# Filter, attention and experts in one kernel: loads issued earlier, two sequences staggered, a wider window in the sum

## The diff under test

Seven edits in the stages from the filter to the sum.

- Filter and inverse DFT: the filter's big tile A is two tiles that outlive it. While the last group is solved, the inverse DFT's first two tables and four of five groups of spectra are loaded into the second tile; a third chunk buffer reorders the last chunks. The inverse DFT keeps the first pair's tokens in SBUF, loads attention's weights and clears attention's tiles into the first tile.
- Products with even and odd weights (`turned_times`) take 64 rows of weights and data, where they took 128 with zeros in half of the weights.
- Sequence 0's output projection and first norm are done in the last steps of the softmax loop; behind it the two sequences are staggered.
- The recurrence takes chunks in pairs; each chunk's 128-row product over 512 columns is two 64-row products over 256 columns.
- The slot plan and the clearing of rows are done at the end of attention.
- Token rows and gates for the sum are loaded in the experts' stage, behind the loads of the first 12 slots.
- The sum has four reply buffers, with no load of tokens or gates.

```diff
@@ orthogonal_filter, sync: at group NGRP - 2, chunk CL - 1
+                            sp.dma_start(late["tab"][:, 0], idft[0]).then_inc(early_in, 16)
+                            for k in range(NGRP - 1):
+                                sp.dma_start(late["zf"][:, k], filtered[k].rearrange("f (c n) -> f c n", c=2)
+                                             ).then_inc(early_in, 16)
+                            sp.dma_start(late["tab"][:, 1], idft[1]).then_inc(early_in, 16)
@@ inverse_dft, tensor
-            pe.wait_ge(once_in, 32)
+            pe.wait_ge(early_in, 16 * (NGRP + 1))
...
+                        if i == 0 and half == 0 and n == 2 * NGRP - 2:
+                            pe.wait_ge(zf_in, 16)
@@ inverse_dft, sync: in the loop over 8 tiles
+                if i == 3:
+                    sp.dma_start(ahead["W"], packed).then_inc(weights_in, 16)
...
@@ inverse_dft, vector and scalar
+            for name in ("BD", "v", "rv", "negm"):
+                dve.memset(ahead[name], 0.0).then_inc(blank, 1)
...
+                act.activation(ahead["t"][:, :, i, :], tok[:, j, 0:2 * C].rearrange("p (q c) -> p q c", q=2),
+                               ACT.Copy).then_inc(kept, 1)
@@ attention, tensor
             def turned_times(q, xT, name, r, n, sem, cols=slice(0, P)):
                 w = PACK[name + "eo"[r]]
-                pe.matmul(bank(q, n), W[:, w.start + cols.start:w.start + cols.stop],
-                          xT[:, q].rearrange("p a t -> p (a t)"), start=True, stop=True).then_inc(SQ[q][sem], 1)
+                half = slice(C * r, C * r + C)
+                pe.matmul(bank(q, n), W[half, w.start + cols.start:w.start + cols.stop],
+                          xT[half, q].rearrange("p a t -> p (a t)"), start=True, stop=True).then_inc(SQ[q][sem], 1)
...
+                    if u in AHEAD_AT:                      # u = 26 to 29
+                        ahead(b, AHEAD_AT[u])
+                    if u == 2 * NC + LAG - 1:
+                        wait_apart(pe, SQ[0]["pr_ready"], b + 1, G["apart"])
+                        turn_one(b, 0, pr, 0, "prt_ps")
...
-                turn(b, pr, 0, "pr_ready", "prt_ps")
...
+                turned_times(0, prT, "rq", 0, 2, "rec_ps")
+                turned_times(0, prT, "rq", 1, 3, "rec_ps")
...
+                turn_one(b, 1, o, 0, "ot_ps")
+                turned_times(0, prT, "rk", 0, 1, "rec_ps")
+                turned_times(0, prT, "rk", 1, 0, "rec_ps")
+                pe.wait_ge(SQ[1]["oT_ready"], b + 1)
+                times(1, oT, "o", 1, "ao_ps")
...
-                            pe.matmul(bank(q, c % 2), tile_of(q, 1, c), BD[:, q, c].rearrange("p h t -> p (h t)"),
-                                      start=True, stop=True).then_inc(S["ia_ps"], 1)
+                            for r in range(2):
+                                half = slice(2 * HP * r, 2 * HP * (r + 1))
+                                last = pe.matmul(bank(q, r)[:, c % 2 * 2 * P:(c % 2 + 1) * 2 * P], tile_of(q, 1, c)[half],
+                                                 BD[half, q, c, 2 * r:2 * r + 2, :].rearrange("p h t -> p (h t)"),
+                                                 start=True, stop=True)
@@ attention, vector: in the softmax loop, at u = 31 and 34
+                    if u == AHEAD_VARIANCE:
+                        dve.wait_ge(G["ao_read"], 2 * b + 2)
+                        variance(0, x)
+                    if u == AHEAD_NORM:
+                        normed(0, pr, 5 * b + 3, "ln1").then_inc(SQ[0]["pr_ready"], 1)
@@ experts, sync
+            loads(0)
+            for b in range(B):
+                sp.dma_start(kept_rows[:, b], tile_rows(tokens1[b + 2])).then_inc(S["kept"], 16)
+                sp.dma_start(kept_gates[:, b], tile_rows(choice_gate[b + 2])).then_inc(S["kept"], 16)
+            with sp.Fori(1, SLOTS // UNROLL) as i:
+                loads(i)
@@ combine, sync
+            for b in range(B):
+                if b >= WINDOW:                            # WINDOW = 4
+                    sp.wait_ge(ready, b - WINDOW + 1)
+                sp.dma_start(got[:, b % WINDOW].rearrange("p i c d -> p i (c d)"),
+                             returned[PIX * TOPK * b:PIX * TOPK * (b + 1), :].rearrange(
+                                 "(p i c) d -> p i (c d)", p=P, c=TOPK)).then_inc(in_done[b % WINDOW], 16)
```

More of the change, by code:

```diff
@@ L283, in chunk_events @@
 def chunk_events(s):
+    last = NGRP - 1
+    if s == SLOT_LAST - 1:
+        yield "make", 0, ("H", last, 0)
+        yield "make", 2, ("H", last, 1)
+        return
+    if s == SLOT_LAST:
+        yield "make", 1, ("H", last, 2)
+        yield "use", 0, ("H", last, 0)
+        yield "make", 0, ("H", last, 3)
+        for c in range(1, CL):
+            yield "use", (0, 2, 1, 0)[c], ("H", last, c)
+        return
     chunks = chunk_order(s)
@@ L887, in _ @@
         def _(sp):
[L888 to L895, removed]
+            sp.dma_start(zf[:, NGRP - 1], filtered[NGRP - 1].rearrange("f (c n) -> f c n", c=2)).then_inc(zf_in, 16)
@@ new lines, in _ @@
+            sp.dma_start(bias_b[:], bias.partition_broadcast(P)).then_inc(bias_in, 16)
+            for i in range(PT):
+                j = i % 2
+                if i >= 2:
+                    sp.wait_ge(added, 2 * i - 2)
+                    sp.dma_start(tab[:, j], idft[i]).then_inc(tab_in[j], 16)
+                sp.dma_start(xt[:, j], base[i * P:(i + 1) * P, :]).then_inc(xt_in[j], 16)
+                if i == 3:
+                    sp.dma_start(ahead["W"], packed).then_inc(weights_in, 16)
+                    sp.dma_start(ahead["PB"], biases).then_inc(weights_in, 16)
+                    sp.dma_start(ahead["F2"], f2).then_inc(weights_in, 16)
+                if i == 4:
+                    sp.dma_start(ahead["R"], rows.partition_broadcast(P)).then_inc(weights_in, 16)
+                    sp.dma_start(ahead["K"], masks).then_inc(weights_in, 16)
@@ L897, in _ @@
+            sp.wait_ge(weights_in, 16 * 5)
         @block.tensor
         def _(pe):
-            pe.wait_ge(once_in, 32)
[L900 to L909, removed]
+            pe.wait_ge(early_in, 16 * (NGRP + 1))
@@ new lines, in _ @@
+            for i in range(PT):
+                j = i % 2
+                if i >= 2:
+                    pe.wait_ge(tab_in[j], 16 * (i // 2))
+                    pe.wait_ge(added, 2 * i - 2)
+                for half in range(2):
+                    for n in range(NGRP * 2):
+                        if i == 0 and half == 0 and n == 2 * NGRP - 2:
+                            pe.wait_ge(zf_in, 16)
+                        last = pe.matmul(ps[:, 2 * j + half, :], tab[:, j, n, :],
+                                         zf[:, n // 2, n % 2, half * BANK:(half + 1) * BANK],
+                                         start=n == 0, stop=n == NGRP * 2 - 1)
+                    last.then_inc(conv, 1)
@@ L911, in _ @@
         @block.gpsimd
         def _(pool):
[L913 to L918, removed]
+            pool.wait_ge(bias_in, 16)
+            for i in range(PT):
+                pool.wait_ge(xt_in[i % 2], 16 * (i // 2 + 1))
+                x = xt[:, i % 2].rearrange("p (b c) -> p b c", c=C)
+                pool.tensor_tensor(x, x, bias_b[:].unsqueeze(1).to_broadcast([P, B, C]), ALU.add).then_inc(biased, 1)
@@ new lines, in _ @@
+            dve.memset(ahead["mx"], -HUGE).then_inc(blank, 1)
+            for i in range(PT):
+                j = i % 2
+                dve.wait_ge(biased, i + 1)
+                if i >= 2:
+                    dve.wait_ge(tok_out[j], 16 * (i // 2))
+                    dve.wait_ge(kept, i - 1)
+                for half in range(2):
+                    cols = slice(half * BANK, (half + 1) * BANK)
+                    dve.wait_ge(conv, 2 * i + half + 1)
+                    dve.tensor_tensor(tok[:, j, cols], xt[:, j, cols], ps[:, 2 * j + half, :],
+                                      ALU.add).then_inc(added, 1)
@@ L932, in _ @@
+            dve.wait_ge(blank, 5)
         @block.scalar
         def _(act):
-            for j in range(2):
[L935 to L942, removed]
+            for i in range(PT):
+                j = i % 2
+                act.wait_ge(added, 2 * i + 2)
+                act.dma_start(tokens[i * P:(i + 1) * P, 0:B, :],
+                              tok[:, j].rearrange("p (b c) -> p b c", c=C)).then_inc(tok_out[j], 16)
+                act.activation(ahead["t"][:, :, i, :], tok[:, j, 0:2 * C].rearrange("p (q c) -> p q c", q=2),
+                               ACT.Copy).then_inc(kept, 1)
@@ L1174, in _, with power @@
         def _(pool):
[L1175 to L1179, removed]
+            def power(n, which=(0, 1)):
+                for q in which:
+                    S = SQ[q]
                     pool.wait_ge(S["lnv"], n + 1)
@@ L1363, in turn_out, with ahead, turn_one @@
                 last.then_inc(G["on_ps"], 1)
+            def ahead(b, n):
+                side_free(b, "ahead", n, None)
+                if n == 0:
```

(112 more changed lines are left out.)

517 lines of the change are left out of this document (247 added, 270 removed).

## The program it belongs to

```python
x = x + conv(group_norm(x))     # 3x3 orthogonal filter, by FFT on 34x34: one solve of a 63x63 matrix per frequency
t = tokens(x)                   # 16 sequences of 1024 tokens, 64 wide
t = t + attn(layer_norm(t))
t = t + experts(layer_norm(t))  # router, 2 of 8 experts per token, hidden width 682

# attn, 4 heads of 16
a  = softmax(causal(q @ k.T / 4)) @ v
pr = ln1(x + a @ o_w + o_b)
Q, K, V = elu(pr @ rq) + 1, elu(pr @ rk) + 1, pr @ rv
seq = (Q . cumsum(K V)) / (Q . cumsum(K) + 1e-6) @ ro
sr = ln2(pr + seq)
m  = gate * pr + (1 - gate) * sr        # gate = sigmoid([pr, sr] @ cg)
y  = ln3(m + gelu(m @ f1) @ f2)
```

## Baseline

| what | value |
| --- | --- |
| time, median of 3 (lowest, highest) | 5197.46 us (5194.74, 5202.04) |
| profiled execution: time, span | 5179.07 us, 5177.3 us |
| TensorE (PE) busy over the span | 3840.4 us, 74% |
| VectorE (DVE), ScalarE (ACT), GpSimd (POOL) busy | 59%, 31%, 22% |
| granted TensorE clock, mean | 0.814 |
| inverse DFT: first load issued, attention's first load issued | 1717.24 us, 1934.61 us |
| TensorE idle before the inverse DFT's matmuls (L906) | 79.5 us, released by a DMA |
| attention: token store (L1155) of the first piece, of the last | 2012.46 us, 4268.00 us |
| stretch 2110 to 4145 us (attention): PE, DVE, ACT busy | 1561.57, 1303.66, 653.71 of 2035 us |
| counts stored, plan table loaded, first slot's rows loaded | 4307.98, 4353.25, 4377.55 us |
| stretch 4400 to 5075 us (experts): PE busy, granted clock | 668.09 of 675 us, 1.00 |
| attention's matmuls over two halves of 64 rows, 512 columns (L1306), 1140 of them in 2110 to 4160 us | 304.8 us busy |

### Profiler output for the unedited kernel

How to read it: one execution, slowest core, us unless ns; L and a number is a source line. 1 busy time by engine, 2 the same in 40 slices (tenths; PEclk the granted TensorE clock), 3 DMA queues, 4 the chain that set the end, 5 groups by cost and what they waited for, 6 DMA issues and landing times. The chain is left out here.

```text
span 5177.3 us, 105483 instructions
## 1 busy us (share of the span) xinstructions
PE 3840.4 (74%) x39792; PEld 2379.8 (46%) x39792; DVE 3073.8 (59%) x7767; ACT 1629.3 (31%) x2710; POOL 1138.4 (22%) x1736
## 2 busy tenths in 40 slices
PE   7883777878675397777777878787777861999991
PEld 5873665768565243443435353444435341333330
DVE  2268769585984017665665757666656663555554
ACT  2232323232223003233232323233242321555550
POOL 2000001000100012324132232414141332434341
PEclk8886676767666698888888979888888975999995
DMA  3110010101000220000000000000000001222224
GB/s 149 48 13 2 7 15 3 18 4 19 2 5 9 63 96 16 13 5 13 2 12 5 6 12 5 13 5 13 5 12 2 9 11 41 86 86 82 83 80 135
DMA packets 223650, 156.17 MB, mean 30 GB/s; under 512 B 168688, under 2 KB 190079, under 8 KB 222248
## 3 DMA queue, kind: packets, MB, share of 16 engines
q1 hardware_dynamic: 199020, 114.14, 8.4%
q0 software_dynamic: 20736, 27.45, 1.7%
q10 hardware_dynamic: 3456, 8.39, 0.4%
HBM read 102.74 MB, written 47.70 MB: 29 GB/s over the span
## 5 line engine op out<-in xcount | busy, mean ns | idle before, releaser
L2250 DVE TENSOR_TENSOR moe_hid<-moe_act,moe_ps 114x512 f32<-114x512 f32 x432 | 296.9, 687 | 335.5 <-ACT moe_act L2166 324.3
L1575 ACT ACTIVATE attn_probs<-attn_ps 128x1024 f32<-128x1024 f32 x320 | 299.9, 939 | 502.4 <-PE attn_ps L1306 500.2
L1306 PE MATMUL attn_ps<-attn_q2BD,attn_qk 64*128 64x512 f32 (+1 forms) x1280 | 343.4, 612 | 128.8 <-DVE attn_mx L1821 82.6
L660 POOL MEMSET orth_A<- 32x48 f32 (+1 forms) x800 | 104.5, 131 | 1442.0 <-PE orth_ps L511 1408.9
L2106 PE MATMUL moe_ps<-moe_xT,moe_W 64*114 64x512 f32 x1728 | 413.9, 610 | 1.4 <-ACT moe_xT L2155 1.4
L1293 PE MATMUL attn_ps<-attn_BD,attn_qk 64*128 64x512 f32 (+1 forms) x1280 | 357.8, 649 | 29.5 <-DVE attn_BD L1809 18.5
L2268 POOL DMA_INDIRECT returned<-moe_y,moe_reply x288 | 276.2, 959 | 456.2 <-DVE moe_y L2239 359.2
L1220 POOL TENSOR_TENSOR attn_probs<-attn_probs,attn_K 128x512 f32<-128x512 f32 x128 | 170.7, 1347 | 897.6 <-ACT attn_probs L1575 897.4
L1206 POOL DMA_INDIRECT sent<-attn_parcel,attn_place_i x288 | 287.3, 998 | 135.9 <-issue 83.7
L2166 ACT ACTIVATE moe_act<-moe_ps 114x512 f32<-114x512 f32 x432 | 258.1, 597 | 143.3 <-PE moe_ps L2106 135.1
L1181 POOL TENSOR_TENSOR attn_rstd<-attn_st,attn_minus_half 128x8 f32<-128x8 f32 x86 | 149.1, 1734 | 577.0 <-DVE attn_st L1667 576.2
(11 more groups left out here) (290 smaller groups left out, 7731.6 us busy)
## 6 DMA issues: line engine op xcount, KB each, us to landing
moe_W<-w SPq DMA_DIRECT2D x72, 342.0 KB
moe_W<-w SPq DMA_DIRECT2D x72, 171.0 KB
moe_x<-sent SPq DMA_DIRECT2D x72, 130.0 KB
sum_got<-returned SPq DMA_DIRECT2D x16, 512.0 KB, 3.3
dft_tab<-dft SPq DMA_DIRECT2D x1, 4640.0 KB, 21.0
spectrum<-dft_spec SPq DMA_DIRECT2D x5, 928.0 KB, 3.6
orth_E<-spectrum SPq DMA_DIRECT2D x20, 232.0 KB
idft_zf<-filtered SPq DMA_DIRECT2D x1, 4640.0 KB
```

What stands on the lines that cost most here:

```text
L1306: last = pe.matmul(pair_banks("score", n)[:, r, late * 2 * P:4 * P], tile_of(q, 1, j)[half], q2BD[half, (TILES2 * q + t) % 2, late:2, :, : ...
L1575: act.activation(probs[:, u % RP, :, late:2].rearrange("p b i h t -> p b (i h t)"), pair_banks("score", u)[:, :, late * 2 * P:4 * P], ACT.Exp,
L2250: dve.tensor_tensor(hid[:, j % 2, c, :], act1[:, c % 3, :], ps[0:EHC, 2 * (c % 3) + 1, :], ALU.mult).then_inc(S["hid_done"], 1)
```

## Measured

The edit saved 5.6% of the run time.

| | before | changed |
| --- | --- | --- |
| time, median | 5199.75 us | 4905.72 us (4895.37 to 4915.37) |
| ratio, 95% interval | 1 | 0.9437 (0.9412 to 0.9463) |
| profiled execution: span | 5177.3 us | 4893.6 us |
| granted TensorE clock, mean | 0.814 | 0.824 |

One of the four executions of the kernel before took 7388.65 us; it counts in the median above but not in the ratio. The two spans differ by 283.7 us.

A forecast was written before the change was run, and what follows sets the result against it. TensorE was taken to bound attention and the experts, loads or VectorE the gaps between stages. Savings of 60 + 25 + 22 + 39 + 200 = 346 us gave about 4852 us, put at 4860, range 4775 to 4960 us.

The forecast's parts named there:

- the sum: Last stage: four buffers leave VectorE's 43 us as the bound, 56 us for about 95, so 39 us go.
- the plan and clearing moved beside the last scatters: End of attention: some 25 us of plan and clearing move beside the last scatters; 22 us go.
- attention's entry: Start of attention: 26 us of work in 60 us, constants, clearing and tokens now ready; 25 us go.
- the iterations: Attention's eight iterations of 282 us: norm wait, 64-row products and staggering save 25 us each, 200 us in all.
- the 64-row products: Attention's recurrence, feed-forward and other even and odd products: overlapping pairs take half the time per product; 12 us an iteration.
- The step that failed: Attention: the first norm's wait, 93 us in eight iterations, goes nearly whole, 10 us each; staggering hides another 3 us.
- Loads ahead of the inverse DFT: Before the inverse DFT: tables and spectra loaded during the filter's last group, reordered last chunks included; 60 us go.
- The way to the other side: Softmax loop: VectorE and the shared bank stall it 45 us an iteration, time near 5210 us; slower had chance 0.02.

## Review

### Why the time came out in the range, and above the forecast

The forecast was 4860 us, in a range of 4775 to 4960; the kernel took 4905.72 us, ratio 0.9437 (0.9412 to 0.9463). Of the 283.7 us between the two profiled spans, 127.0 are eight iterations of attention that got 15.9 us shorter each, 67.4 the inverse DFT, 42.2 the sum, 22.6 the plan and clearing moved beside the last scatters, 15.6 attention's entry, and 8.9 what is left. The forecast's terms add up to 346 us, 62 more: the iterations gave 73 us less than forecast and attention's entry 9 less, and the filter with the inverse DFT gave 15 more, the sum 3 more. Without the 18 us on top the time would be near 4924 us, still inside the range.

**The main cause, attention's iterations.** Each iteration handles two sequences: a softmax loop, a first norm, a linear recurrence over 8 chunks, a feed-forward. By the stretches of an iteration, about 9 of the 15.9 us were saved where products now take 64 rows for 128: 2.3 us ahead of the loop, 2.9 in the recurrence, 3.6 in the feed-forward. About 6 are the loop and the stretch behind it together, where the order of work changed. Part by part, undone alone in the changed kernel: with the products with even and odd weights over 128 rows again, attention's stage took 87.2 us more and the kernel 4980.72 us; with each chunk's product in the recurrence over 128 rows, 20.6 us more and 4925.99 us. The two together weren't run. Of the first, 11.0 us an iteration, only about 7 stand where these products do; 1.9 are the recurrence, at a lower granted clock, and the rest other stretches whose code stayed. The feed-forward's eight products took 9.29 us over 128 rows and 5.63 over 64. The Trainium skill, TensorEngine Tiling (Array Packing), Theoretical Speedup, gives up to a factor of 2 for a small dimension of at most 64; the trace has 9.29 to 5.63, a factor of 1.65. The forecast counted 12 us an iteration for the 64-row products; about 9 is the smaller of the two misses in this stage. In the recurrence they spared TensorE 6.4 us an iteration, but putting back the 128 rows cost the stretch only 2.1: VectorE is busy 26.61 of the 30.20 us there.

**The step that failed.** It was that TensorE's wait for the first norm, 93 us in eight iterations, would go nearly whole, 10 us each, with 3 us more by staggering the two sequences, and it put the growth of the softmax loop at nothing. The wait did go from where it stood (93.0 to 10.6 us). But the norm is done for both sequences, 0 and 1, and only sequence 0's was moved into the loop. TensorE's time line behind the loop, in the kernel before, one iteration (`attn_pr` is the norm's result, and its products are transposes, called turns here); the loop's last product ends at 2408.2:

```profile
2424.14 1.12 PE L1263 MATMUL attn_ps<-attn_K,attn_pr 128*128 128x128 f32 x4 [8.45 <-DVE attn_pr L1676]
2427.97 1.12 PE L1263 MATMUL attn_ps<-attn_K,attn_pr 128*128 128x128 f32 x4 [2.72 <-DVE attn_pr L1676]
...
2441.08 1.09 PE L1453 MATMUL attn_ps<-attn_K,attn_qk 128*128 128x128 f32 x8 [1.12 <-DVE attn_qk L1873]
...
2453.96 2.87 PE L1469 MATMUL attn_ps<-attn_BD,attn_qk 128*128 128x512 f32 x3
```

And in the changed kernel, where that product ends at 2302.6:

```profile
2302.51 1.12 PE L1461 MATMUL attn_ps<-halves,attn_pr 128*128 128x128 f32 x4
...
2315.53 1.72 PE L1551 MATMUL attn_ps<-halves,attn_qk 128*128 128x128 f32 x8 [4.38 <-DVE attn_qk L2009]
2318.73 1.09 PE L1461 MATMUL attn_ps<-halves,attn_pr 128*128 128x128 f32 x4 [1.48 <-DVE attn_pr L1806]
2319.61 3.10 PE L1558 MATMUL attn_ps<-halves,attn_rk 128*128 128x68 f32 x14
2322.64 3.68 PE L1341 MATMUL attn_ps<-attn_prT,halves 64*128 64x512 f32 x8
...
2332.30 1.97 PE L1551 MATMUL attn_ps<-halves,attn_qk 128*128 128x128 f32 x8 [3.87 <-DVE attn_qk L2009]
...
2338.69 1.65 PE L1586 MATMUL attn_ps<-halves,attn_qk 64*128 64x256 f32 x6
```

The second turn of the norm's result, sequence 1's, came 19.8 us behind the loop before and comes 16.1 us behind it now, only 3.7 us earlier; the recurrence needs both. The stretch to the recurrence still shrank by 9.7 us, since sequence 0's products are out of the way when sequence 1 comes, and the loop grew by 3.5 us for the work moved in: 6.2 us net where 13 were forecast. That sequence 1's chain holds the stretch was shown twice: with six VectorE operations of its norm shortened by 2.8 us together, the stretch fell by 2.4, and with 14 small products of sequence 0's chunk sums moved out of its way, by 2.0. With sequence 0's norm moved back out of the loop, the loop fell by 3.4 us, the stretch grew by 16.7, and the kernel took 5022.86 us; but then the two norms stand one behind the other, which they did not in the kernel before, so this shows what the norm's place in the loop is worth in the new order, and not the gain over the old one.

**Why even those gains may not arrive.** In both runs that shortened the stretch behind the loop attention's stage got longer: by 10.4 us with the short norm (4922.4 us) and by 20.5 with the 14 products moved (4934.68 us), where the same code of attention differed by 5.9 us between two kernels. With the products moved, the last 8 us of every recurrence ran at a granted clock of 0.52 to 0.57, where six of the changed kernel's eight have 1.00, and the recurrence took 33.6 us for 31.2. In the Trainium skill, TensorE: Matmul & The Clock Gate, HAM oscillation, waits throttle TensorE, so that its next burst starts at the low clock. The trace agrees in part: in the changed kernel the clock is 0.73 in a stretch with TensorE busy 17.63 of 30.80 us ahead of the recurrence and 0.91 in the recurrence's first 22 us. But the fall to 0.55 came while TensorE was busy 7.89 of 8 us; in the iteration looked at, the only wait next to them, 1.57 us for VectorE, ended 0.1 us into them, and the changed kernel has the same wait of 1.57 us in its recurrence and kept the full clock. What decides where the low part falls stays open.

**The other terms.** Loads ahead of the inverse DFT: 60 us forecast, 67.4 in its stage; with the loads put back to the stage's beginning alone it took 46.5 us more, and the kernel 4957.94 us. The filter's 7.8 us can't be told from its own spread, 1505 to 1521 us with the same code in six kernels. Attention's entry gave 15.6 us for 25: of the 60 us that were read, with 26 us of TensorE's work in them, only 23.5 stood ahead of the first turn, and from there to the first product for maxima the first iteration took 16.5 us before and takes 16.2. The plan gave 22.6 for 22. The sum gave 42.2 for 39: VectorE bounds it as forecast, 40.06 of 48.4 us busy, and both figures of the term were too long, 95 us for 90.5 and 56 for 48.3. The edits at the entry, the plan and the sum weren't undone one by one; their gains are read from the two profiles. The way to the other side, that the softmax loop stalls by 45 us an iteration, did not come: it grew by 3.5. An iteration was put at 282 us and takes 287.6; no term rests on it.

### What to carry to other kernels

Where two chains run side by side into one consumer, moving one of them away gains only what the other does not hold; look up in the time line when the later one arrives. A product with half its rows zero is worth cutting in half rows where TensorE ends last: here putting the rows back cost about 7 us of a 272 us iteration where the products stand, for two changed lines, and 11 us in all. Judge a change of a few us ahead of dense TensorE work by the whole iteration, since the clock may take it back.

### What the runs showed of the hardware

- A small change in what stands ahead is enough for a low part of the granted clock to fall into a dense stretch: the last 8 us of the recurrence had 1.00 in six of eight iterations of the changed kernel, and 0.52 to 0.57 in all eight with 14 small products moved and the stretch ahead 2 us shorter. The part was low in four of eight with sequence 0's norm behind the loop, in seven of eight with the even and odd products over 128 rows, and in none with the recurrence's products over 128 rows. Within the changed kernel too, the recurrence took 30.2 us in six of eight iterations and 34.3 and 33.8 in the other two, with the same instructions and a clock of 0.63 and 0.52 in its last 8 us.
- The same filter code took 1505 to 1521 us in six kernels, at a mean granted clock of 0.68 or 0.69 between 400 and 1600 us.
- Halving the rows of a product did not halve its time: eight products went from 9.29 to 5.63 us, and a chunk of the recurrence from 1.03 to 0.63 us, in pairs that overlap.
